# Attention 1 of a fused block: the order of TensorE's score matmuls is changed

## The edit

The scores and maxima of sequence `s + 1` run in the same loop pass as the transposed scores, exponentials and weighing of sequence `s`; those of sequence 0 stand ahead of the loop, as does a third query and key projection, and the projections run three sequences ahead. For each group of heads, full matmuls of both kinds of scores come first and then the small ones of both kinds; the four groups are weighed in two pairs; the turn of the maxima writes all 128 rows instead of 32. PSUM banks and their waits are dealt out anew. The copy of the left-over keys goes from VectorE to GpSimd. In attention 2 the values (latents with tokens on the partitions) are no longer projected a second time but turned by a matmul with an identity from the latents that the projection for rotation has left in `raw`. Attention 2's weights are loaded after the stacks of sequence 2 instead of 0. The diff, cut; from the loop's order on, removed lines are left out (the old order is above).

```diff
-    nmax_parts = sb("a_nmax_parts", [P, 2, 2, HEADS], BF16)
+    nmax_parts = sb("a_nmax_parts", [P, 2, P], BF16)
+    own_max = nmax_parts[:, :, SPLIT * HD1:].rearrange("p i (a h) -> p i a h", a=2)
...
-    S_BANK, ST_BANK, OUT_BANK = (0, 2, 0, 2), (4, 0, 2, 0), (4, 5, 2, 3)
+    S_BANK, ST_BANK, OUT_BANK = (4, 0, 2, 4), (0, 2, 0, 2), (4, 5, 2, 3)
+    FIRST = 3
     MAX_BANK = 6
     STAT_BANK = 7
+
+    def qk_bank(n, which):
+
+        return (4 if n < FIRST else 0) + which
...
+        if n < FIRST:
+            need(pe, sem["qk"], 2 * (n - 1) + which + 1)
         else:
-            need(pe, sem["ou_odd"], PAIRS * (n - 3) + 1)
-        need(pe, sem["qk"], 2 * (n - 1) + which + 1)
+            pe.wait_ge(sem["exp"], GROUPS * (n - FIRST) + 3)
...
+    def project_v_rem(pe, n):
+
+        need(pe, sem["nt"], PAIRS * n)
...
     def scores(pe, s, g):
 
         if g == 0:
             stack_done(pe, s)
-            need(pe, sem["exp"], GROUPS * s)
-        elif g == 1:
-            need(pe, sem["ou_even"], PAIRS * s)
-            need(pe, sem["ou_odd"], PAIRS * s)
+            if s == 0:
+                pe.wait_ge(sem["qk"], 2 * FIRST)
+            else:
+                pe.wait_ge(sem["max"], GROUPS * s)
+        elif g < 3:
+            need(pe, sem["exp"], GROUPS * (s - 1) + g)
+        elif s == 0:
+            pe.wait_ge(sem["max"], 1)
         else:
-            pe.wait_ge(sem["max"], GROUPS * s + g - 1)
+            pe.wait_ge(sem["ou_even"], PAIRS * (s - 1) + 1)
+            pe.wait_ge(sem["ou_odd"], PAIRS * (s - 1) + 1)
...
+    def scores_rem(pe, s, g):
...
-        pe.matmul(ps[rows, MAX_BANK, 0:P], nmax_parts[:, 0].rearrange("p a h -> p (a h)"), ident[:], start=True, stop=True)
-        pe.matmul(ps[rows, MAX_BANK, P:T], nmax_parts[:, 1].rearrange("p a h -> p (a h)"), place[:],
-                  start=True, stop=True).then_inc(sem["nmt"], 1)
-
-    def scores_t(pe, s, g, projected=0):
+        pe.matmul(ps[:, MAX_BANK, 0:P], nmax_parts[:, 0, :], ident[:], start=True, stop=True)
+        pe.matmul(ps[:, MAX_BANK, P:T], nmax_parts[:, 1, :], place[:], start=True, stop=True).then_inc(sem["nmt"], 1)
...
-            need(pe, sem["qk"], 2 * projected)
-        elif g < 3:
-            pe.wait_ge(sem["max"], GROUPS * s + g + 2)
+            if 0 < s <= seqs - FIRST:
+                pe.wait_ge(sem["qk"], 2 * (s + FIRST))
+        elif g == 1:
+            need(pe, sem["ou_even"], PAIRS * s)
+            need(pe, sem["ou_odd"], PAIRS * s)
+        elif s < seqs - 1:
+            pe.wait_ge(sem["max"], GROUPS * (s + 1) + g)
         else:
-            pe.wait_ge(sem["exp"], GROUPS * s + 2)
+            pe.wait_ge(sem["exp"], GROUPS * s + g - 1)
...
+    def scores_t_rem(pe, s, g):
+
+        if g == 0:
+            pe.wait_ge(sem["krem"], s + 1)
...
+    def weigh(pe, s, p, pair):
+
+        if pair == 0:
             pe.wait_ge(sem["vout"], s + 1)
-        b = ps[:, OUT_BANK[g], 0:T]
-        pe.matmul(b, v_place(p, g), prob_rem[g % 2][:], start=True, stop=False)
-        for j in heads:
-            mm = pe.matmul(b[Q * j:Q * j + Q], v_main[p][:, HPG * g + j, :], prob[g % 2][:, j, :],
-                           start=False, stop=True)
-        mm.then_inc(sem["pv"], 1)
+            if s < seqs - 1:
+                pe.wait_ge(sem["max"], GROUPS * (s + 1) + 1)
+        pe.wait_ge(sem["exp"], GROUPS * s + 2 * pair + 2)
+        own = range(2 * pair, 2 * pair + 2)
+        for g in own:
+            pe.matmul(ps[:, OUT_BANK[g], 0:T], v_place(p, g), prob_rem[g % 2][:], start=True, stop=False)
+        for g in own:
+            for j in heads:
+                mm = pe.matmul(ps[Q * j:Q * j + Q, OUT_BANK[g], 0:T], v_main[p][:, HPG * g + j, :], prob[g % 2][:, j, :],
+                               start=False, stop=True)
+            mm.then_inc(sem["pv"], 1)
...
-    def copy_keys_rem(dve, s):
-
-        stack_done(dve, s)
-        need(dve, sem["st"], GROUPS * s)
+    def copy_keys_rem(pool, s):
...
     def project_v(pe, n):
 
         pe.wait_ge(sem["qnl"], n + 1)
+        pe.wait_ge(sem["raw"], n + 1)
+        if n == 0:
+            pe.wait_ge(first_sem["max"], GROUPS * seqs)
         for i, first in enumerate((0, REM)):
-            for k in range(DT):
-                mm = pe.matmul(ps[:, 4, i * LAT:(i + 1) * LAT], xr[:, k, first:first + P], wkva[:, k, 0:LAT],
-                               start=(k == 0), stop=(k == DT - 1))
+            mm = pe.matmul(ps[:, 4, i * LAT:(i + 1) * LAT], raw[:, GROUPS, first:first + P], shared.ident_f[:, 0:LAT],
+                           start=True, stop=True)
...
-                    if s == 0:
+                    if s == 2:
...
+                A.project_qk(pe, 2, 0)
+                A.project_qk(pe, 2, 1)
+                A.mean(pe, 3)
                 pe.wait_ge(a_sem["tables"], A.TABLES)
                 pe.wait_ge(b_sem["absorbed"], 2)
                 A.scores(pe, 0, 0)
+                A.scores_rem(pe, 0, 0)
+                A.scores(pe, 0, 1)
+                A.scores_rem(pe, 0, 1)
+                A.scores(pe, 0, 2)
+                A.scores_rem(pe, 0, 2)
+                A.var(pe, 3)
+                A.turn_max(pe, 0, 0)
+                A.scores(pe, 0, 3)
+                A.scores_rem(pe, 0, 3)
+                A.turn_max(pe, 0, 1)
                 for s in range(seqs):
+                    n, m, k, b, p = s + 1, s + 3, s + 4, s + 4 - seqs, s % 2
+                    if n == last:
+                        pe.wait_ge(b_sem["raw"], 1)
+                    elif s == last:
+                        pe.wait_ge(b_sem["qnl"], 1)
+                    A.scores_t(pe, s, 0)
+                    if n < seqs:
+                        A.scores(pe, n, 0)
+                    A.scores_t_rem(pe, s, 0)
+                    if n < seqs:
+                        A.scores_rem(pe, n, 0)
+                        A.project_v_rem(pe, n)
+                        A.project_v(pe, n)
+                    else:
+                        B.project_v(pe, 0)
+                    if k < seqs:
+                        A.mean(pe, k)
                     elif b < 2:
                         B.mean(pe, b)
+                    A.scores_t(pe, s, 1)
+                    if n < seqs:
+                        A.scores(pe, n, 1)
+                    A.scores_t_rem(pe, s, 1)
+                    if n < seqs:
+                        A.scores_rem(pe, n, 1)
+                    if s > 0 and k < seqs:
+                        A.fc(pe, s - 1, a_sem["xc"], k + 1)
+                    elif s > 0:
+                        A.fc(pe, s - 1, b_sem["xc"] if b < 2 else b_sem["nb"], min(b + 1, 2))
+                    if s == last:
+                        pe.wait_ge(b_sem["vout"], 1)
+                    A.weigh(pe, s, p, 0)
+                    A.scores_t(pe, s, 2)
+                    if n < seqs:
+                        A.scores(pe, n, 2)
+                    A.scores_t_rem(pe, s, 2)
+                    if n < seqs:
+                        A.scores_rem(pe, n, 2)
+                    if k < seqs:
+                        A.var(pe, k)
+                    elif b < 2:
+                        B.var(pe, b)
+                    if n < seqs:
+                        A.turn_max(pe, n, 0)
+                    if m < seqs:
+                        A.project_qk(pe, m, 0)
+                    elif m == seqs:
                         pe.wait_ge(b_sem["weights"], B.WEIGHTS)
                         pe.wait_ge(b_sem["tables"], B.TABLES)
                         pe.wait_ge(b_sem["const"], B.CONST)
                         B.project_rope(pe, 0)
                     elif n == last:
                         B.project_nope(pe, 0)
+                    A.scores_t(pe, s, 3)
+                    if n < seqs:
+                        A.scores(pe, n, 3)
+                    A.scores_t_rem(pe, s, 3)
+                    if n < seqs:
+                        A.scores_rem(pe, n, 3)
                     if m < seqs:
+                        A.project_qk(pe, m, 1)
                     A.weigh(pe, s, p, 1)
+                    if n < seqs:
+                        A.turn_max(pe, n, 1)
...
+                A.centre(dve, 3)
                 A.maxima(dve, 0, 0)
+                A.maxima(dve, 0, 1)
+                A.split_max(dve, 0, 0)
+                A.maxima(dve, 0, 2)
+                A.spread_max(dve, 0, 0)
+                A.spread_max(dve, 0, 1)
+                A.maxima(dve, 0, 3)
+                A.split_max(dve, 0, 1)
+                A.spread_max(dve, 0, 2)
+                A.spread_max(dve, 0, 3)
                 for s in range(seqs):
+                    n, k, b, p = s + 1, s + 4, s + 4 - seqs, s % 2
+                    if n < seqs:
+                        A.maxima(dve, n, 0)
+                    if k < seqs:
+                        A.centre(dve, k)
                     elif b < 2:
                         B.centre(dve, b)
+                    if n < seqs:
+                        A.v_out(dve, n, 1 - p)
```

(148 more changed lines are left out.)

121 lines of the change are left out of this document (30 added, 91 removed).

## The computation

```python
h = concat(patch_embedding(x), txt)                 # 144 tokens x 256
xn = layernorm(h)
# attention 1: 16 heads of 16
qkv = xn @ qkv_w.T + qkv_b
attn = softmax(q @ k.T * 16**-0.5)
h = h + (attn @ v) @ fc_w.T + fc_b + xn
# attention 2 (latent keys and values), then 9 experts of which each token takes 2 and the shared one
x = layernorm(h); xr = rmsnorm(x)
ckv = xr @ Wkva; kv_latent, k_rope = ckv[:32], ckv[32:]
x = x + causal_attention(xr @ Wq, kv_latent @ Wkvb, rope(k_rope)) @ Wo
return h + x + moe(rmsnorm(x))
```

## Where the time went without the edit

| what | value |
| --- | --- |
| time, median of 3 runs (lowest to highest) | 439.11 us (437.66 to 440.43) |
| the profiled execution's own time | 437.69 us |
| its span, slowest core (all 8 cores) | 435.9 us (432.2 to 435.9) |
| TensorE busy over the span | 385.6 us, 88% |
| VectorE, ScalarE, GpSimd busy | 247.3, 226.5, 160.9 us |
| chain of work that ended last | TensorE 47%, VectorE 23%, ScalarE 9%, issue 8%, DMA 5% |
| starts of L332 (values' projection) in attention 1 | 53.44, 68.90, 83.50, 98.09, 112.67, ..., 149.33 us |

### One profiled run, no edit

The page is one execution under the profiler, slowest core; times in us unless marked ns, Lnnn a source line. Parts: engine busy times, 40 slices in busy tenths (PEclk is TensorE's granted clock), DMA queues, the critical chain, the costliest instruction groups (busy, mean ns, idle before and its releaser), DMA issues.

```text
span 435.9 us, 9998 instructions; the slowest of 8 cores (432.2 to 435.9 us)
## 1 busy us (share of the span) xinstructions
PE 385.6 (88%) x3808; PEld 316.6 (73%) x3808; DVE 247.3 (57%) x687; ACT 226.5 (52%) x513; POOL 160.9 (37%) x185
## 2 busy tenths in 40 slices
PE   5566799999989859899999999999889998999997
PEld 4545466566657526787878787878567998998996
DVE  5253487788757692745747474737263445545433
ACT  1240655666564435566767675856646443343231
POOL 2362344444334420525162332323351452353231
PEclk9695699999989857999999999999999999999999
DMA  7978554365424111143333334140300000000101
GB/s 192 247 167 219 124 123 106 73 113 117 105 53 111 29 35 49 47 104 102 116 85 106 83 102 99 49 110 21 91 2 2 2 0 2 36 2 0 38 0 38
DMA packets 22528, 33.75 MB, mean 77 GB/s; under 512 B 5916, under 2 KB 14012, under 8 KB 22480
## 3 DMA queue, kind: packets, MB, share of 16 engines
q1 hardware_dynamic: 20896, 31.84, 29.4%
q0 software_dynamic: 864, 0.85, 1.3%
q10 hardware_dynamic: 720, 0.41, 0.3%
HBM read 18.54 MB, written 5.90 MB: 56 GB/s over the span
## 4 chain that ended last, share of the span: by engine, by line
PE 47%; DVE 23%; ACT 9%; issue 8%; DMA 5%; POOL 4%; SPq 1%; ACTq 0%; DVEq 0%; POOLq 0%
PE psum L1390 10%; PE psum L1415 5%; DMA a_spill<-a_part 4%; DVE a_nmax L463 4%; PE psum L954 3%; PE psum L403 2%; PE psum L405 2%; POOL b_roped_lo L1178 2%; PE psum L844 2%; PE psum L418 2%; DMA e_patches<-in_patches 2%; PE psum L389 2%; DVE a_nmax_parts L478 1%; PE psum L817 1%; ACT b_stack_b L1117 1%
## 5 line engine op out<-in xcount | busy, mean ns | idle before, releaser
L1390 PE MATMUL psum<-m_xn,m_up 128*128 128x384 f32 x324 | 61.6, 339 | 0.0
L1390 PEld LDWEIGHTS psum<-m_xn,m_up 128*128 128x128 f32 x324 | 56.3, 188 | 0.9 <-issue 0.6
L1586 POOL TENSOR_TENSOR m_hidden<-m_hidden,m_hidden 128x384 fp32r<-128x384 f32 x26 | 26.9, 1034 | 57.8 <-ACT m_hidden L1565 57.8
L1565 ACT ACTIVATE m_hidden<-m_hidden 128x384 fp32r<-128x384 f32 x26 | 13.7, 526 | 46.8 <-DVE m_hidden L1501 41.0
L1172 POOL TENSOR_TENSOR b_with_cos<-b_raw,b_rope_cos 128x720 f32<-128x720 f32 x8 | 13.7, 1714 | 60.2 <-ACT b_raw L1099 60.2
L1498 DVE TENSOR_TENSOR m_gated<-psum,m_silu 128x384 f32<-128x384 f32 x23 | 12.8, 558 | 40.2 <-PE psum L1390 25.8
L1415 PE MATMUL psum<-m_hidden,m_down 128*128 128x384 f32 x156 | 31.2, 336 | 0.0
L463 DVE TENSOR_REDUCE a_nmax<-psum 128x4 f32<-128x576 f32 x32 | 24.1, 752 | 8.0 <-PE psum L358 7.7
L1415 PEld LDWEIGHTS psum<-m_hidden,m_down 128*128 128x128 f32 x156 | 27.5, 188 | 0.0
L562 ACT ACTIVATE a_prob<-psum 128x576 f32<-128x576 f32 x32 | 20.8, 651 | 10.2 <-PE psum L393 9.7
L324 PE MATMUL psum<-a_xn,a_wqk 128*128 128x144 f32 x128 | 22.7, 333 | 1.5 <-DVE a_xn L433 1.5
(11 more groups left out here) (249 smaller groups left out, 1021.9 us busy)
## 6 DMA issues: line engine op xcount, KB each, us to landing
a_stacks<-a_spill SPq DMA_DIRECT2D x48, 144.0 KB, 4.0
a_spill<-a_part SPq DMA_DIRECT2D x32, 144.0 KB, 3.1
b_stacks<-b_nope SPq DMA_DIRECT2D x64, 72.0 KB, 2.0
b_stacks<-b_roped_hi SPq DMA_DIRECT2D x32, 72.0 KB, 2.1
b_stacks<-b_roped_lo SPq DMA_DIRECT2D x32, 72.0 KB, 2.1
m_raw_up<-in_up SPq DMA_DIRECT2D x4, 512.0 KB, 4.6
m_raw_down<-in_down SPq DMA_DIRECT2D x4, 256.0 KB, 4.5
h<-in_txt SPq DMA_DIRECT2D x2, 448.0 KB, 8.3
```

Of the source, the lines that this page charges most:

```text
L1390: mm = pe.matmul(gu[b][w][:, 0:width], up_parts[a][:, i, k, w, :], xn_parts[p][x][:, k, :], start=(j == 0 and k == 0), stop=(j == 2 and k ...
L1586: pool.tensor_tensor(hidden_parts[b][1][:], hidden[b][:], hidden_parts[b][0][:].bitcast(F32), ALU.subtract).then_inc(sem["lo"], 1)
```

## Forecast, written ahead of the run

The prediction took TensorE to bound attention 1's loop, with VectorE nearly binding next. Its terms, 14 + 5 + 3.5 - 4 = 18.5 us saved, gave 420.5 us, range 409 to 432 us.

## Measured

New time over old: 0.9537, so faster.

The kernel after takes 419.28 us (median) against 439.11 us; the ratio is 0.9537, with a 95% interval of 0.9505 to 0.9568. The prediction was 420.5 us, range 409 to 432 us. The profiled execution's slowest core spans 417.2 us, against 435.9 us. A few executions show a lower granted clock on a whole die and take longer; ratios, and from here on medians, leave them out, which makes the kernel after 419.14 us.

The account below looks back on a forecast made before the run.

Parts of the forecast that it names:

- The gathering: Attention 1's loop: nine fewer pairs of full and 32-column matmuls a pass at 0.22 us, 2.0 us for each sequence.
- VectorE as the next limit: Attention 1's loop: VectorE, up to 12.4 us for each sequence less the copy, nearly binds next; 12.6 us taken.
- The waits: Attention 1's loop: another sequence's work fills TensorE's waits for spread maxima (0.54 us) and the split, some 0.5 us.
- The passes with attention 2's first steps: Last two periods of attention 1, 18.3 us each: projecting a sequence earlier gives 5 us back of 7 lost.
- Sequence 0 ahead of the loop: Before attention 1's loop: sequence 0's scores and maxima run nearly alone, 4 us lost.
- The values turned in attention 2: Attention 2's chain: the turn halves L844's 1.04 us, 0.5 us in each of 7 sequences, 3.5 us.
- The rival: Attention 1: bank waits make TensorE await maxima, 1.5 us more in 8 passes, 447 us; slower by over 1%: 0.05.

## Looking back

### Why the prediction was right in its time, and which of its terms were mis-sized

The main cause is the order: one sequence's scores and maxima stand beside the transposed scores of the sequence before, and attention 2's first steps are spread over the passes. With the matmuls grouped as before, the new order alone took 429.88 us against 438.67, 8.8 us less (about 1.7 of them from attention 2's turned values, which it keeps), and on the median core attention 2 started 11.0 of the 17.4 us sooner (173.03 to 162.00 us; 155.66 with all of the change). The gathering of full and 32-column matmuls gives the other 6.3 us there, and it needs the new order: in the old order alone it gave 1.7 us (436.96 against 438.67 us). On the slowest core, which sets the time, it came to 10.7 us on top of the order, part of which is one core's late weight transfer.

- **The gathering, 2.0 us for each sequence.** The forecast counted nine changes of array shape fewer a pass and took their price off the pass. The price was about right: with the grouping put back into the new order, TensorE was busy for 52.68 us in four passes, and 45.53 us with the gathering, 1.8 us a pass. That changes of shape cost time shows in one row: two groups' scores take 0.85 us gathered, twice 0.53 us not. The Trainium skill (TensorEngine Tiling (Array Packing), "Key Properties") states that changing the tiling mode drains TensorE; the trace agrees in that a change has a price. The step that failed is that this would come out of the pass: 13.80 became 13.09 us, 0.7 us, because TensorE's idle time rose from 2.54 to 6.81 us in four passes. It waited 2.1 us for GpSimd's key copy, 2.3 for its division and 2.4 for exponentials. The forecast took VectorE as the next limit; none of these waits was directly for it.
- **The waits, 0.5 us for each sequence.** The order with the old grouping shortened the pass from 14.83 to 13.80 us on the median core, 1.0 us. On a core that kept the full clock in both kernels it was 0.7 us, of which 0.33 was idle time: before, all of TensorE's 3.8 us of waits in four passes were for the spread and split maxima, and with the order none was, but 2.0 us for the key copy and 0.6 for an exponential. The other 0.38 is shorter busy time, whose cause isn't shown. The remaining 0.3 us is the clock, which the forecast did not count: in the kernel before 6 of 32 such passes ran at 0.89 and took 1.0 to 1.3 us more, with the gathering alone 8 of 32, and in the two kernels with the new order none of 64. The forecast had 2.5 us a pass for this term and the one above together and took 0.5 back for VectorE; 1.7 were measured, so the pass came to 13.1 us on average (12.9 for an ordinary one) where 12.6 had been forecast.
- **The passes with attention 2's first steps, 5 us back beyond the usual gain.** The place was right, the size too small. The two passes went from 39.69 to 28.04 us, 11.7 us, of which two usual gains of 1.7 are 3.5, so 8.2 us were given back. All of it is the order's: with the old grouping they took 27.96 us. Before, TensorE was idle for 8.36 of 40.14 us on one core, waiting for the odd groups' outputs (2.2), the split maxima (1.9), the spread maxima (1.5) and three steps of attention 2 (2.0) most of all, and its clock averaged 0.82; with the order alone it was idle for 1.97 us at a clock of 1.00, and nearly as many matmuls took 5.8 us less.
- **Sequence 0 ahead of the loop, 4 us lost.** The loss falls at both ends: the first transposed scores start 1.8 us later, and the last pass, which has no next sequence to fill it, takes 2.6 us more. But the first pass shortens by 4.0 us, 2.3 more than the usual gain, so that only 2.1 us were lost in all. A price was missed: with attention 2's weights loaded behind the first stacks as before, the new order takes 424.03 us, 4.9 us more. The later load, which the forecast passed over, avoids that; in the old order it changes nothing (438.74 against 439.31 us).
- **The values turned in attention 2, 3.5 us.** Too much: with the values projected again attention 2 took 1.7 us longer on the median core (the kernel 2.7 us, 421.84). Between the kernels before and after, five periods shortened by 1.71 us, 0.34 us each instead of 0.5. TensorE's busy time in them fell by only 2.05 us, 0.41 each, so about half of the miss is the price, taken as half of 1.04 us, and the other half went into waits.
- **The rival** that new bank waits couple the two sequences did not happen at its price (its terms sum to 447.6 us, not 447): waits did grow, from 1.04 to 1.55 us in an ordinary pass, but under the work saved, and in the four passes traced none of them was for maxima.

So the time came out within 1.4 us of the forecast partly by luck. As the median core shows it, seven usual gains of 1.7 us were 12.2 us (14 forecast), the passes before attention 2 gave 8.2 (5), the two ends cost 2.1 (4) and attention 2 gave 1.2 (3.5): 19.5 us against a forecast of 18.5, with four errors of 1.8 to 3.2 us that cancel. And the forecast gave the larger part to the gathering, where the order had it.

What stays open: the order as it was run contains several things, scores one sequence ahead, attention 2's steps moved between passes, GpSimd's key copy, new banks and the later load, of which only the load was run apart. How the 11.0 us, and the 8.2 in them, divide between the others isn't shown. With the old grouping the spans of the cores lay 6 to 10 us apart in all three undisturbed executions, against 2 to 4 us for the kernel after. In the one that was traced, the slowest core's lateness comes for the most part from a 3.67 us wait for a weight transfer before its first scores; whether that holds for the other two isn't shown.

### What to carry to other kernels

Shorter work on the busiest engine is worth only what the chains beside it let through: here the same idea gave 1.7 us where TensorE had to wait for maxima and exponentials anyway, and 6.3 us on the median core once another sequence's work stood in those waits. Look first for passes in which the engine both waits and runs at the low clock: in the two before attention 2, filling the waits took out 6.4 us of idle time, and another 5.8 us of busy time went as the clock rose from 0.82 to 1.00. When an order is moved forward, check what else stands in the queue ahead of its first transfers: a load that had slack in the old order cost 4.9 us in the new one.

### What the runs showed of the hardware that was not expected

In the kernel with the new order and the old grouping, one core's TensorE ran nearly its whole first pass at the lower of its two clock levels (1.2 of 2.4 GHz) though it was hardly ever idle. The window of that pass, core 1:

```profile
47.30:64.90 17.60, 17.40 (x128) 11.47 (x127) 9.01 (x29) 6.24 (x17) 3.94 (x6) 0.52 0.65 127
```

It was busy for 17.40 of 17.60 us at a granted clock of 0.52, after some 7 us in which it had waited 4.9 us for sequence 0's maxima. Core 3 of the same run had waited 4.5 us for them and was at 0.82 over its first pass, which took 14.82 us instead of 19.17. So the same program, after much the same waits, can pay 4 us more on one core than on its neighbour, and the slowest core sets the time; what decides between them these runs do not show.
